# One top MLP over all 128 samples, in place of one over 96 samples and one over 32

## The diff under test

The seven early steps are taken out of TensorE's and ScalarE's lists. The last MLP takes all 128 columns instead of 32, and `y` leaves in one transfer instead of two. The early MLP's waits for the loads of the MLP's weights stand ahead of the last MLP, and TensorE waits for the last product before it writes `rep`.

```diff
-MLP_STEPS = (30, 30, 31, 31, 32, 32, 33)
...
-            for samples, copied in ((slice(0, EARLY), 7), (slice(EARLY, SAMPLES), 11)):
-                sp.wait_ge(mlp_act, copied)
-                sp.dma_start(y[:, samples], y_sb[:, samples]).then_inc(y_out, 16)
-            sp.wait_ge(y_out, 32)
+            sp.wait_ge(mlp_act, 4)
+            sp.dma_start(y, y_sb[:, :]).then_inc(y_out, 16)
+            sp.wait_ge(y_out, 16)
...
# ScalarE, in the loop over the groups
-                for i, at in enumerate(MLP_STEPS):
-                    if at == g - 1:
-                        keep_top(i)
...
# ScalarE, behind the loop
+            act.wait_ge(top_in, 16 * TOP_LOADS)
             for m in (0, 2):
-                act.wait_ge(mlp_mm, 7 + m + 1)
-                nc.scalar.activation(mlp1[m][:, EARLY:], rep[:, m, 0:QS], ACT.Relu, bias=bt1_sb[:, m:m + 1])\
+                act.wait_ge(mlp_mm, m + 1)
+                nc.scalar.activation(mlp1[m][:, :], rep[:, m, 0:SAMPLES], ACT.Relu, bias=bt1_sb[:, m:m + 1])\
                     .then_inc(mlp_act, 1)
...
# TensorE
             for g in range(N):
                 weigh(g)
-                for i, at in enumerate(MLP_STEPS):
-                    if at == g:
-                        top_early(i)
...
+            pe.wait_ge(top_in, 16 * TOP_LOADS)
             pe.wait_ge(direct_summed, NB)
-            pe.wait_ge(mlp_act, 7)
+            pe.wait_ge(direct_done, NB)
+            pe.wait_ge(prod_done, products_to(N - 1))
             for m in range(H1 // P):
-                nc.tensor.matmul(rep[:, m, 0:QS], wt1_dir[:, m * P:(m + 1) * P], top_dir[:, EARLY:],
+                nc.tensor.matmul(rep[:, m, 0:SAMPLES], wt1_dir[:, m * P:(m + 1) * P], top_dir[:, :],
                                  start=True, stop=False)
             pe.wait_ge(cur_summed, LAST + HALVES)
             for m in range(H1 // P):
-                nc.tensor.matmul(rep[:, m, 0:QS], wt1_cur[:, m * P:(m + 1) * P], top_cur[:, EARLY:],
+                nc.tensor.matmul(rep[:, m, 0:SAMPLES], wt1_cur[:, m * P:(m + 1) * P], top_cur[:, :],
                                  start=False, stop=True).then_inc(mlp_mm, 1)
```

More of the change, by code:

```diff
@@ L55 @@
 LAST = NB - 1
-EARLY = START[LAST] // D
 GROUP = 4
@@ L226, in copies @@
             return acc[0:K0, BANK_COPY[b], 0:WIDTH[b]]
-        def top_out(i):
-            return acc[:, (0, 2)[i % 2], 0:EARLY]
         @block.sync
@@ L305, in keep @@
                 nc.scalar.activation(direct0[:, cols(b)], sums(0, b)[HID:P], ACT.Relu).then_inc(direct_done, 1)
[L307 to L318, removed]
             for g in range(N):
@@ L338, in _ @@
                     .then_inc(cur1_done, 1)
+            act.wait_ge(top_in, 16 * TOP_LOADS)
             for m in (0, 2):
-                act.wait_ge(mlp_mm, 7 + m + 1)
-                nc.scalar.activation(mlp1[m][:, EARLY:], rep[:, m, 0:QS], ACT.Relu, bias=bt1_sb[:, m:m + 1])\
+                act.wait_ge(mlp_mm, m + 1)
+                nc.scalar.activation(mlp1[m][:, :], rep[:, m, 0:SAMPLES], ACT.Relu, bias=bt1_sb[:, m:m + 1])\
                     .then_inc(mlp_act, 1)
-            act.wait_ge(mlp_mm, 12)
-            nc.scalar.activation(mlp2[0][:, EARLY:], acc[:, 0, 0:QS], ACT.Relu, bias=bt2_sb[:, 0:1])\
+            act.wait_ge(mlp_mm, 5)
+            nc.scalar.activation(mlp2[0][:, :], acc[:, 0, 0:SAMPLES], ACT.Relu, bias=bt2_sb[:, 0:1])\
                 .then_inc(mlp_act, 1)
-            act.wait_ge(mlp_mm, 14)
-            nc.scalar.activation(y_sb[:, EARLY:], acc[0:1, 3, 0:QS], ACT.Copy).then_inc(mlp_act, 1)
+            act.wait_ge(mlp_mm, 7)
+            nc.scalar.activation(y_sb[:, :], acc[0:1, 3, 0:SAMPLES], ACT.Copy).then_inc(mlp_act, 1)
         @block.vector
@@ L441, in _ @@
                 dve.wait_ge(cur1_done, NB + half)
-                at = EARLY + half * HS
+                at = SAMPLES - QS + half * HS
                 nc.vector.tensor_reduce(top_cur[:, at:at + HS], half_of(cur1[:, cols(LAST)], half)
                                         .rearrange("p d b -> p b d"), AX.X, ALU.add).then_inc(cur_summed, 1)
+            dve.wait_ge(top_in, 16 * TOP_LOADS)
             for m in (1, 3):
-                dve.wait_ge(top_in, 16 * TOP_LOADS)
-                dve.wait_ge(mlp_mm, 7 + m + 1)
-                nc.vector.tensor_scalar(mlp1[m][:, EARLY:], rep[:, m, 0:QS], bt1_sb[:, m:m + 1],
+                dve.wait_ge(mlp_mm, m + 1)
+                nc.vector.tensor_scalar(mlp1[m][:, :], rep[:, m, 0:SAMPLES], bt1_sb[:, m:m + 1],
                                         0.0, ALU.add, ALU.max).then_inc(mlp_vec, 1)
-            dve.wait_ge(mlp_mm, 13)
-            nc.vector.tensor_scalar(mlp2[1][:, EARLY:], acc[:, 2, 0:QS], bt2_sb[:, 1:2], 0.0, ALU.add, ALU.max)\
+            dve.wait_ge(mlp_mm, 6)
+            nc.vector.tensor_scalar(mlp2[1][:, :], acc[:, 2, 0:SAMPLES], bt2_sb[:, 1:2], 0.0, ALU.add, ALU.max)\
               .then_inc(mlp_vec, 1)
@@ L575, in weigh @@
                 last.then_inc(main_done, 1)
[L577 to L599, removed]
             FIRST_SPLIT = next(g for g in range(N) if split_of(g))
@@ L627, in _ @@
                     if m == 0:
-                        pe.wait_ge(*((mlp_vec, c // 2 + 1) if c % 2 else (mlp_act, 7 + c // 2 + 1)))
-                    last = nc.tensor.matmul(acc[:, 2 * m, 0:QS], wt2_sb[:, c, m * P:(m + 1) * P], mlp1[c][:, EARLY:],
+                        pe.wait_ge(*((mlp_vec, c // 2 + 1) if c % 2 else (mlp_act, c // 2 + 1)))
+                    last = nc.tensor.matmul(acc[:, 2 * m, 0:SAMPLES], wt2_sb[:, c, m * P:(m + 1) * P], mlp1[c][:, :],
                                             start=(c == 0), stop=(c == H1 // P - 1))
@@ L632, in _ @@
             for c in range(H2 // P):
-                pe.wait_ge(*((mlp_vec, 3) if c else (mlp_act, 10)))
-                last = nc.tensor.matmul(acc[0:1, 3, 0:QS], wt3_sb[:, c:c + 1], mlp2[c][:, EARLY:],
+                pe.wait_ge(*((mlp_vec, 3) if c else (mlp_act, 3)))
+                last = nc.tensor.matmul(acc[0:1, 3, 0:SAMPLES], wt3_sb[:, c:c + 1], mlp2[c][:, :],
                                         start=(c == 0), stop=(c == H2 // P - 1))
```

## What the kernel has to compute

```python
z0 = einsum('bid,bjd->bdij', x0, x0).reshape(B, D, F0 * F0)
cur0 = relu(einsum('bdk,kl->bld', z0, W0))             # L = 128
next_h, direct0 = split(cur0, 2, axis=1)
z1 = einsum('bid,bjd->bdij', x0, next_h).reshape(B, D, F0 * Fk)
cur1 = relu(einsum('bdk,kl->bld', z1, W1))
z = sum(concatenate([direct0, cur1], axis=1), axis=-1)  # 64 + 128 features
h = concatenate([z, dense_ctx], axis=1)                 # 208
h = maximum(h @ W_top1 + b_top1, 0.0)                   # 512
h = maximum(h @ W_top2 + b_top2, 0.0)                   # 256
y = h @ W_top3                                          # 1
```

## Where the time went without the edit

| what | value |
| --- | --- |
| time, median of 3 runs | 159.09 us (158.73 to 159.16) |
| the profiled execution | 158.2 us, span of its slowest core (core 7) 156.4 us |
| spans of the eight cores | 152.4 to 156.4 us |
| busy in core 7's span | TensorE 131.0 us (84%), VectorE 91.8, GpSimd 67.6, ScalarE 34.5 |
| chain that ended last, by engine | PE 39%, DVE 11%, issue 2%, ACT 2% |
| last weighing but one and last, start in the chain, first four passes over 512 columns | 142.57 us, 1.75 us; 146.12 us, 1.91 us |
| the last weighing, with its ending pass | 146.12 to 149.42 us |
| ScalarE's ReLU of 128x32, and its copy of 1x32 | 288 ns; 187 ns |
| core 7's granted clock, 149.4 to 152 us; 152 to 156.4 us | 1.00; 0.67 |

### One profiled run, no edit

The page is one execution under the profiler, slowest core; times in us unless marked ns, Lnnn a source line. Parts: engine busy times, 40 slices in busy tenths (PEclk is TensorE's granted clock), DMA queues, the critical chain, the costliest instruction groups (busy, mean ns, idle before and its releaser), DMA issues.

```text
span 156.4 us, 1425 instructions; the slowest of 8 cores (152.4 to 156.4 us)
## 1 busy us (share of the span) xinstructions
PE 131.0 (84%) x539; PEld 73.1 (47%) x539; DVE 91.8 (59%) x108; ACT 34.5 (22%) x61; POOL 67.6 (43%) x57
## 2 busy tenths in 40 slices
PE   0081699599997799777999996989999997999985
PEld 0021367476774533433543452445335445657564
DVE  0006360548979773796655899867666975650240
ACT  3000000902001000503002452230227241244031
POOL 0677430264542575325546670660068253652100
PEclk9999999999999999996999999999999999999996
DMA  3793649000000000000000000000000000000000
GB/s 34 200 250 58 225 116 233 11 5 4 8 4 2 4 7 6 6 4 4 4 2 5 2 0 0 0 4 0 0 0 0 0 0 0 0 4 2 0 2 0
DMA packets 3999, 4.72 MB, mean 30 GB/s; under 512 B 1614, under 2 KB 2526, under 8 KB 3992
## 3 DMA queue, kind: packets, MB, share of 16 engines
q1 hardware_dynamic: 2712, 4.30, 10.2%
q0 software_dynamic: 1280, 0.33, 3.1%
HBM read 4.63 MB, written 0.00 MB: 30 GB/s over the span
## 4 chain that ended last, share of the span: by engine, by line
PE 39%; DVE 11%; issue 2%; ACT 2%; DVEq 0%
PE acc L556 22%; DVE z L389 7%; PE acc L574 2%; PE acc L572 2%; PE acc L573 2%; PE rep L513 2%; PE rep L498 2%; PE acc L629 1%; PE acc L593 1%; DVE parts L368 1%; DVE top_cur L443 1%; PE rep L623 1%; PE acc L587 1%; DVE top_dir L408 1%; ACT z_high L294 1%
## 5 line engine op out<-in xcount | busy, mean ns | idle before, releaser
L556 PE MATMUL acc<-z,w_sb 128*128 128x256 f32 (+4 forms) x214 | 84.4, 522 | 0.0
L389 DVE TENSOR_TENSOR z<-rep,hidden 128x1024 f32<-128x1024 f32 x40 | 47.4, 1216 | 26.8 <-PE rep L513 13.6
L260 POOL DMA_INDIRECT gathered<-table,rows_at x40 | 39.6, 991 | 45.2 <-DVE z L389 31.6
L556 PEld LDWEIGHTS acc<-z,w_sb 128*128 128x128 f32 (+2 forms) x214 | 40.1, 201 | 20.6 <-issue 14.1
L277 POOL TENSOR_TENSOR z_low<-z,z_high 128x1024 fp32r<-128x1024 f32 (+1 forms) x13 | 27.8, 2138 | 32.1 <-ACT z_high L294 32.0
L294 ACT ACTIVATE z_high<-z 128x1024 fp32r<-128x1024 f32 (+1 forms) x18 | 15.2, 863 | 46.5 <-DVE z L389 46.5
L389 DVE TENSOR_TENSOR z<-rep,x_copies 117x1024 f32<-117x1024 f32 (+2 forms) x16 | 16.9, 1087 | 13.0 <-PE rep L498 4.3
L572 PE MATMUL acc<-z_high,w_high 128*128 128x512 f32 x25 | 15.8, 634 | 0.0
L605 PE MATMUL rep<-sel_half_sb 128*128 128x512 bf16 x8 | 3.6, 631 | 7.7 <-DMA sel_half_sb<-sel_half 7.7
L574 PE MATMUL acc<-z_low,w_high 128*128 128x512 f32 x25 | 9.8, 394 | 0.0
L573 PE MATMUL acc<-z_high,w_low 128*128 128x512 f32 x25 | 9.8, 392 | 0.0
(11 more groups left out here) (60 smaller groups left out, 80.4 us busy)
## 6 DMA issues: line engine op xcount, KB each, us to landing
w_sb<-w SPq DMA_DIRECT2D x5, 256.0 KB
gathered<-table,rows_at POOLq DMA_INDIRECT x40
sel_half_sb<-sel_half SPq DMA_DIRECT2D x1, 512.0 KB, 6.0
wt_sb<-wt SPq DMA_DIRECT2D x1, 512.0 KB
w_sb<-w_a SPq DMA_DIRECT2D x1, 409.5 KB
w_t<-w_b SPq DMA_DIRECT2D x1, 409.5 KB
sel_sb<-sel SPq DMA_DIRECT2D x1, 256.0 KB
wt_cur<-wt SPq DMA_DIRECT2D x1, 256.0 KB
```

The costliest lines, as they stand in the source:

```text
L260: pool.indirect_dma_start(out=gathered[:, q, turn, :], out_offset=None, in_=table, in_offset=bass.IndirectOffsetOnAxis(ap=rows_at[:, q, tu ...
L389: nc.vector.tensor_tensor(z[0:rows, g % NZ, a:e, 0:width], rep[0:rows, a:e, 0:width], over_tiles(other, e - a), ALU.mult).then_inc(prod_do ...
L556: last = nc.tensor.matmul(out, w, z[0:k, slot, j, 0:width], start=(part == 0 and j == whole[0]), stop=(final and not split and j == whole[ ...
```

## On the chip

The kernel now needs 3.2% less time.

| what | before | after |
| --- | --- | --- |
| median of 4 runs | 158.91 us (158.43 to 159.16) | 153.80 us (153.61 to 153.93) |
| ratio, 95% interval | | 0.9684 (0.9666 to 0.9702) |
| the profiled execution, span of its slowest core | 158.2 us, 156.4 us (core 7) | 153.93 us, 152.1 us (core 1) |
| last weighing's end to the end of the copy of `y`, slowest core | 149.41 to 154.86: 5.45 us | 144.75 to 150.52: 5.77 us |
| the same, over the eight cores | 5.2 to 7.5 us | 5.8 us on each |

What follows compares the result with a forecast made beforehand. TensorE was taken to bound the stretch, with the early MLP in its chain of waits. 159.09 - 5.3 + 0.7 = 154.5, plus 0.5 allowed for the clock, gave 155.0 us, between 153.4 and 157.0.

Steps and rivals of the forecast that it cites:

- The passes and the wait stand on the path; taking them out gives 5.3 us.: TensorE's chain after weighing 30: the early MLP's wait and passes, 2.28, 0.86, 1.76 and 0.42 us, come out for 5.3.
- Nothing else becomes the limit, and ScalarE is freed as well.: Weighings 31 and 32: their inputs are ready in time; without early ReLUs on ScalarE, GpSimd's part of the split comes earlier.
- A pass over 128 columns costs little more than one over 32.: Last MLP on TensorE: 96-column passes and quarters of 512-column passes take 0.11 us each; wider passes add 0.2 us.
- The wider end costs 0.7 us.: Last MLP at 128 columns: 0.5 us for four longer ReLU steps in a row and 0.2 for the passes.
- The clock: at half clock 128 columns no longer hide, so 0.5 us is to be allowed.: Last MLP on a core at half clock: 24 passes cost up to 2.6 us more; 0.5 is allowed, giving 155.0.
- The way to no gain, a clock that falls one weighing earlier.: Last weighing: denser weighings lose the clock earlier, its 3.3 us doubles, giving 160.4 us; a slower kernel got 0.04.

## Looking back

### Why the prediction was right, and where it was off

The main cause: the early MLP cost TensorE time in its own chain, 4.1 us for its passes and 1.3 for its wait, measured by putting each back alone. Both were saved nearly whole, because a pass of the MLP costs about the same at 32, 96 and 128 columns. The kernel went from 158.91 to 153.80 us, 5.1 less; 155.0 had been forecast, between 153.4 and 157.0. A weighing is TensorE's matmuls on one of the 35 groups.

- *The passes and the wait stand on the path; taking them out gives 5.3 us.* Right. With the passes alone put back, without ReLUs or waits, the kernel took 157.93 us, so they cost 4.1. With nothing but the wait for `top_cur`, VectorE's sum for the MLP, put back it took 155.06, so that cost 1.26. Together that is 5.4. In the two traces the stretch from the end of weighing 30 to the end of the last weighing went from 19.0 to 13.4 us, 5.6 less and 0.3 more than forecast: the first passes of a weighing behind the MLP's had been slower too.
- *Nothing else becomes the limit, and ScalarE is freed as well.* The first half is right: weighings 31 to 34 now start 3.6, 3.6 and 3.1 us apart, filled by their own passes and, in the first two, a replication. The second half is true of ScalarE and worth nothing seen here. With the early passes in place and no ReLUs behind them the stretch from the end of weighing 29 to the end of the last took 21.4 to 21.5 us on every core, and so it did with the ReLUs and without the wait.
- *A pass over 128 columns costs little more than one over 32.* Right. At full clock the 16 passes of the second layer take 1.80 us at 32 columns, 1.76 at 96 and 1.92 at 128, and 1.82 at 128 where the ReLUs ahead of them were left at 32 columns. Each pass loads its own 128 columns of weights. The Trainium skill, "TensorE: Matmul & The Clock Gate", section "LDWEIGHTS (loading the stationary operand)", says that a load's time goes by the columns of the weights and not by their rows; its formula gives an estimate of 107 ns for 128 columns. In the trace the row of one load lasts longer, 191 ns, and overlaps the next, but the passes follow one another at 1.76/16 = 110 ns, close to it, and the loads of 80 rows last 191 ns like those of 128.
- *The wider end costs 0.7 us.* Nearly right: from the last weighing to the copy of `y` it is 5.23 us on the quickest core before and 5.77 on all cores after, so 0.5. Each ReLU grew by 80 to 100 ns. Against the slowest core before (5.45 us) it is only 0.3.
- *The clock: at half clock 128 columns no longer hide, so 0.5 us is to be allowed.* This step failed, and in its sign. It took the clock of the old end (0.50 on one core) as given and priced the wide passes at it. But the narrow passes paid for that clock already: on that core the 16 passes of the second layer took 3.43 us, 214 ns each, against 1.80 at full clock. What passes of 128 columns take at half clock no run shows. And the width itself moved the clock. With 128 columns the clock was 1.00 to the end of the second layer on all eight cores. With the last MLP of the changed kernel cut to 32 columns it fell on every core, the second layer took 2.08 to 3.43 us, and the kernel took 154.09 us with a quarter of that work. With the ReLUs left at 32 and only the passes widened to 128 again, the second layer took 1.82 us on all cores and the kernel 153.67. Without the allowance the sum was 154.5. The range held all the same: the 1.2 us between 155.0 and 153.80 are this 0.5, about 0.3 each in the stretch and at the end, and 0.2 by which the kernel before took less than the 159.09 of the sum.
- *The way to no gain, a clock that falls one weighing earlier.* It did not come: in the changed kernel the last weighing is at 1.00 and takes 3.1 us.

The same clock hides gains. The kernel before, freed of the wait alone, took 158.84 us, as if the wait cost nothing, since its narrow last MLP then ran mostly at half clock (second layer 2.8 to 3.4 us on the eight cores). With the passes of that MLP widened to 128 columns it took 157.72, and the second layer 1.8 us on each core. Why the same narrow MLP lost the clock within the second layer on five cores of the kernel before and only behind it on three, and within it or ahead of it on all eight once the wait was gone, stays open.

### What to carry to other kernels

Where a matmul costs about the same at 32 columns as at 128, as here, two MLPs over parts of the columns cost twice the passes of one over all of them. Merge them, if the columns fit one pass, even when the merged one stands wholly at the end. Work that is placed early "in the gaps" of an engine that has none is simply added, and brings its waits along. Read the granted clock in the stretch that a change leaves behind as well as in the one that it shortens: a saving of 1.4 us was there in the trace and not in the time, because the end behind it ran at a granted clock of 0.52 on the slowest core.

### What the runs showed of the hardware that was not expected

TensorE's clock fell from 2.4 to 1.2 GHz in a stretch in which the engine was busy most of the time. In the changed kernel with 32 columns in the last MLP, core 3 shows TensorE busy 2.07 of 2.64 us, with one gap of 0.57, and then 2.51 of 2.51, and the clock granted in the latter is 0.68. With 128 columns the rows look alike (2.23 of 2.73, with a gap of 0.50, then 1.92 of 1.92), and the clock is 1.00. The busy share of a profile does not tell these two apart. The Trainium skill, "TensorE: Matmul & The Clock Gate", section "What's actually happening", says that the throttled state is the default and that activity releases it. That it is the default no run here shows; the runs do show that narrow passes one behind another did not keep it released. At half clock a pass of 32 columns took 3.43/16 = 214 ns, against 112 at full clock; a pass of 128 columns took 114 to 120 ns at full clock.
